# Graph layer: three or four of 25 tiles per chunk without a gather, chunks written out, two columns per bitwise instruction

### What is the reference?

```python
h = jnp.maximum(_layernorm(x, axis=-1), 0.0)          # x: 12,500 nodes x 64
out = jnp.concatenate([h[src], edge_attr], axis=1)    # 400,000 edges, sorted by dst
out = selu(out @ W1a + b1a) @ W1b + b1b
summed = segment_sum(out, dst, 12500); counts = segment_sum(ones, dst, 12500)
mean = summed / jnp.maximum(counts, 1.0)[:, None]
h2 = jnp.concatenate([h, mean, u[batch]], axis=1)     # batch is all zeros
result = x + selu(h2 @ W2a + b2a) @ W2b + b2b
```

### What does the change do?

Even chunks make three tiles without a gather, odd chunks four (22 or 21 gathers are left). VectorE fills 176 or 236 columns, two per instruction: `((-1, 0) & a) ^ b` gives `a ^ b` and `b`; `choose_halves` undoes the first with one more XOR over all pairs, after a copy of the second ones. ScalarE fills 160 or 228. The loops over chunks are written out for all engines; SyncE, not ScalarE, stores the finished nodes; the gather's indices have four buffers; and ScalarE's wait on `cols_ok` moves from ahead of its exp to ahead of its fill.

```diff
-LEFT_TILES = ((2, 4), (4, 4))
+LEFT_TILES = (((2, 4), (3, 4), (4, 4)), ((1, 4), (2, 4), (3, 4), (4, 4)))
-DVE_TURNS = (20, 16, 16, 16, 20)
-ACT_TURNS = (24, 24, 24, 24, 24)
+DVE_TURNS = ((40, 36, 32, 32, 36), (48, 48, 48, 48, 44))
+ACT_TURNS = ((40, 36, 36, 28, 20), (52, 52, 48, 44, 32))
...
-        idx = [sb(f"idx{b}", [128, CHUNK_TILES], I32) for b in range(2)]
+        idx = [sb(f"idx{b}", [128, CHUNK_TILES], I32) for b in range(4)]
...
@@ SyncE
+            def store_nodes(m):
+                sp.dma_start(out[m * M:(m + 1) * M, :], o_st[:, m % 2, :]).then_inc(o_out[m % 2], 16)
...
+            for c in range(2, CHUNKS):
+                step(c)
@@ GpSimd
-            with pool.Fori(0, (CHUNKS - 5) // 2) as i:
-                gather_chunk(i * 2 + 4, 0, i + 3)
-                gather_chunk(i * 2 + 5, 1, i + 3)
+            for c in range(2, CHUNKS):
+                gather_chunk(c)
@@ ScalarE
+            def fill(c, par, q):
+                if q == 0:
+                    act.wait_ge(list_in[par], (c + 1) // 2 * 48)
+                    act.sem_inc(fill_step, 1)
+                    if c >= RAW:
+                        act.wait_ge(cols_ok, c - 1)
+                        act.sem_inc(fill_step, 1)
...
-                node_store(m, par, nd, o_out[par])
...
-            with act.Fori(0, (CHUNKS - 3) // 2) as i:
-                turn[0] = i
-                chunk(i * 2 + 2, 0)
-                chunk(i * 2 + 3, 1)
+            for c in range(2, CHUNKS):
+                chunk(c, c % 2, fills=c + 1 < CHUNKS)
@@ VectorE
+            link(nc.vector.memset(both_ps[:, 0:1], -1))
+            link(nc.vector.memset(both_ps[:, 1:2], 0))
...
-                    for e, value in zip(range(e0, e0 + n), listed):
-                        k = e - DVE_COLS[0]
-                        last = nc.vector.tensor_reduce(out=dve_ps[:, k:k + 1], in_=pairs[:, held_at(value, PAIRS_AT, NODES // 2)],
-                                                       op=ALU.add, axis=AX.X)
+                    for e in range(0, n, 2):
+                        k = e0 + e - DVE_COLS[par][0]
+                        a, b = (pairs_i[:, held_at(value, PAIRS_AT, NODES // 2)] for value in listed[e:e + 2])
+                        last = nc.vector.tensor_scalar(dve_ps[par][:, k:k + 2].bitcast(I32), both_ps, a, b,
+                                                       ALU.bitwise_and, ALU.bitwise_xor)
...
+                link(nc.vector.tensor_copy(second, mixed[:, :, 1]))
+                link(nc.vector.tensor_tensor(mixed[:, :, 0], mixed[:, :, 0], second, ALU.bitwise_xor))
...
-                    if fills:
-                        dve.wait_ge(cols_ok, c - 1)
-                        dve.sem_inc(cols_step, 1)
```

More of the change, by code:

```diff
@@ L65 @@
 NODE_Y = 128
-LEFT_TILES = ((2, 4), (4, 4))
-LEFT = len(LEFT_TILES) * TILE
+LEFT_TILES = (((2, 4), (3, 4), (4, 4)), ((1, 4), (2, 4), (3, 4), (4, 4)))
 ROWS = 48
-ROWS_AT = LEFT - ROWS
-DVE_COLS = range(0, 88)
-ACT_COLS = range(88, ROWS_AT)
-DVE_TURNS = (20, 16, 16, 16, 20)
-ACT_TURNS = (24, 24, 24, 24, 24)
-assert sum(DVE_TURNS) == len(DVE_COLS) and sum(ACT_TURNS) == len(ACT_COLS)
+COLS = [len(tiles) * TILE - ROWS for tiles in LEFT_TILES]
+COLS_MAX = max(COLS)
+LEFT = COLS_MAX + ROWS
+DVE_TURNS = ((40, 36, 32, 32, 36), (48, 48, 48, 48, 44))
+ACT_TURNS = ((40, 36, 36, 28, 20), (52, 52, 48, 44, 32))
+DVE_COLS = [range(0, sum(turns)) for turns in DVE_TURNS]
+ACT_COLS = [range(sum(turns), n) for turns, n in zip(DVE_TURNS, COLS)]
+assert all(sum(turns) == len(which) for turns, which in zip(ACT_TURNS, ACT_COLS))
+DVE_MAX = max(map(len, DVE_COLS))
+ACT_MAX = max(map(len, ACT_COLS))
 ROUND = 8388608.0
@@ L78 @@
 M = NODES // CHUNKS
-GATHERS = [GT - sum(g == q for g, _ in LEFT_TILES) for q in range(CG)]
-LAST_GATHERS = GATHERS[CG - 1]
+GATHERS = [[GT - sum(g == q for g, _ in tiles) for q in range(CG)] for tiles in LEFT_TILES]
+LAST_GATHERS = [of_group[CG - 1] for of_group in GATHERS]
 assert M * CHUNKS == NODES and M <= 128
@@ L86, in build @@
     row_dram = nc.dram_tensor("row_of", (CHUNKS, ROWS), I32, kind="Internal").ap()
-    pair_dram = nc.dram_tensor("pair_of", (CHUNKS, LEFT), I32, kind="Internal").ap()
-    half_dram = nc.dram_tensor("half_of", (2, CHUNKS, LEFT), F32, kind="Internal").ap()
+    pair_dram = nc.dram_tensor("pair_of", (CHUNKS, COLS_MAX), I32, kind="Internal").ap()
+    half_dram = nc.dram_tensor("half_of", (2, CHUNKS, COLS_MAX), F32, kind="Internal").ap()
     h_dram = nc.dram_tensor("normed", (NODES, D), F32, kind="Internal").ap()
@@ L118, in build @@
         W_dup = sb("W_dup", [128, D])
-        cols = sb("cols", [128, 2, LEFT])
+        cols = sb("cols", [128, 2, max(map(len, LEFT_TILES)) * TILE])
         row = [sb(f"row{b}", [1, ROWS], I32) for b in range(2)]
+        seconds = sb("seconds", [128, DVE_MAX // 2], I32)
         mid = sb("mid", [128, 1])
@@ L159, in build @@
         spare = (TILES + GROUPS + 3) // 4 * 4
[L160 to L168, removed]
+        half = x_sb[:, spare:spare + 2 * COLS_MAX].rearrange("p (b e) -> p b e", b=2)
+        pair_at = spare + 2 * COLS_MAX
+        pair = [x_sb[0:1, pair_at + b * (COLS_MAX):pair_at + (b + 1) * (COLS_MAX)].bitcast(I32) for b in range(2)]
+        assert COLS_MAX % 8 == 0 and pair_at + 2 * (COLS_MAX) <= NT * D
+        window_at = sq[0:1, :, :, :].rearrange("p b t d -> p (b t d)")[:, 0:8 * CHUNKS].bitcast(I32)
+        scratch = hot[0:CHUNKS, :, :, :].rearrange("p q t w -> p (q t w)")
+        left = scratch[:, 0:LEFT].bitcast(I32)
+        pair_of = left[:, 0:COLS_MAX]
+        row_of = scratch[:, LEFT:LEFT + ROWS].bitcast(I32)
+        whole = Z[0:CHUNKS, :, :].rearrange("p b d -> p (b d)")[:, 0:COLS_MAX]
+        even = whole
+        odd = E[0:CHUNKS, :, :].rearrange("p b d -> p (b d)")[:, 0:COLS_MAX]
         late_mask = x_sb[:, TILES:TILES + GROUPS]
@@ L186, in build @@
         iota_ps = ps[:, 5, 0:WIN]
-        dve_ps = ps[:, 5, BANK - len(DVE_COLS):BANK]
-        act_ps = ps[:, 3, 0:len(ACT_COLS)]
+        pairs_i = pairs[:, :].bitcast(I32)
+        both_ps = ps[:, 5, WIN:WIN + 2].bitcast(I32)
+        dve_ps = [ps[:, 5, BANK - (b + 1) * DVE_MAX:BANK - b * DVE_MAX] for b in range(2)]
+        act_ps = [ps[:, 3, 0:ACT_MAX]] * 2
         due_ps = ps[:, 5, WIN + 2 * LT:WIN + 2 * LT + CHUNKS]
@@ L242, in build @@
         cols_step = sem("cols_step")
+        fill_step = sem("fill_step")
         dve_filled = sem("dve_filled")
@@ L248, in build @@
         ea_in = [sem(f"ea_in{b}") for b in range(2)]
-        idx_in = [sem(f"idx_in{b}") for b in range(2)]
+        idx_in = [sem(f"idx_in{b}") for b in range(4)]
         raw_in = [sem(f"raw_in{b}") for b in range(len(RAW_TILES))]
@@ L344, in _, with load_idx, gathered @@
         def _(sp):
-            def load_idx(c, par):
-                sp.dma_start(idx[par][:, :], src_t[:, bass.ds(c * CHUNK_TILES, CHUNK_TILES)]).then_inc(idx_in[par], 16)
+            def load_idx(c):
+                if c >= 4:
+                    for signal, count in gathered(c - 4):
+                        sp.wait_ge(signal, count)
+                        sp.sem_inc(rows_step, 1)
+                sp.dma_start(idx[c % 4][:, :], src_t[:, c * CHUNK_TILES:(c + 1) * CHUNK_TILES]).then_inc(idx_in[c % 4], 16)
+            def gathered(c):
+                if c < RAW:
+                    return [(raw_in[j], 16 * RAW_TILES[j]) for j in range(len(RAW_TILES))
+                            if raw_first[j] < (c + 1) * CHUNK_TILES]
+                return [(g_in[c % 2 * CG + CG - 1], c // 2 * (16 * LAST_GATHERS[c % 2]))]
             def load_edges(c, par):
@@ L354, in load_nodes @@
                     sp.dma_start(hx[:, par, j, :], t[bass.ds(m * M, M), :]).then_inc(signal, 16)
+            def store_nodes(m):
+                sp.dma_start(out[m * M:(m + 1) * M, :], o_st[:, m % 2, :]).then_inc(o_out[m % 2], 16)
             def load_lists(c, par):
-                sp.dma_start(pair[par][:, 0:ROWS_AT], pair_dram[bass.ds(c, 1), 0:ROWS_AT]).then_inc(list_in[par], 16)
+                sp.dma_start(pair[par][:, 0:COLS[par]], pair_dram[bass.ds(c, 1), 0:COLS[par]]).then_inc(list_in[par], 16)
                 for j in range(2):
-                    sp.dma_start(half[j * D:(j + 1) * D, par, 0:ROWS_AT],
-                                 half_dram[j, bass.ds(c, 1), 0:ROWS_AT].broadcast_to((D, ROWS_AT))
+                    sp.dma_start(half[j * D:(j + 1) * D, par, 0:COLS[par]],
+                                 half_dram[j, bass.ds(c, 1), 0:COLS[par]].broadcast_to((D, COLS[par]))
                                  ).then_inc(list_in[par], 16)
@@ L366, in fetch_rows @@
             def fetch_rows(par):
-                s = par * CG + LEFT_TILES[-1][0]
-                t = LEFT_TILES[-1][1]
+                q, t = LEFT_TILES[par][-1]
+                s = par * CG + q
                 for r0, n in runs(range(ROWS)):
@@ L378, in _ @@
             P_flat = P_dram.rearrange("(o n) d -> o (n d)", o=1)
-            load_idx(0, 0)
+            load_idx(0)
```

(168 more changed lines are left out.)

### Where does the old version spend its time?

The page is one execution under the profiler, slowest core; times in us unless marked ns, Lnnn a source line. Parts: engine busy times, 40 slices in busy tenths (PEclk is TensorE's granted clock), DMA queues, the critical chain, the costliest instruction groups (busy, mean ns, idle before and its releaser), DMA issues.

```text
span 3645.1 us, 89270 instructions
## 1 busy us (share of the span) xinstructions
PE 2414.8 (66%) x14225; PEld 2337.7 (64%) x14225; DVE 1766.9 (48%) x14540; ACT 2107.7 (58%) x16618; POOL 2717.4 (75%) x2887
## 2 busy tenths in 40 slices
PE   5876666666666666666666766666666666766666
PEld 4876666666666666666666666666666666666665
DVE  6554544444544444444444544445444444444443
ACT  5665655555655555555555655555555555655554
POOL 6577777777777777777777777777777777777775
PEclk9555555555555555555555555555555555555555
DMA  7333323233323333322333323333333332333331
GB/s 177 65 63 70 61 60 60 60 70 61 61 60 60 61 70 61 60 60 60 66 63 64 61 61 61 61 70 62 61 61 61 71 62 61 61 61 64 66 64 34
DMA packets 197752, 236.65 MB, mean 65 GB/s; under 512 B 125011, under 2 KB 141378, under 8 KB 189445
## 3 DMA queue, kind: packets, MB, share of 16 engines
q1 hardware_dynamic: 91386, 136.38, 17.2%
q0 software_dynamic: 92128, 94.52, 14.0%
q10 hardware_dynamic: 14058, 4.23, 0.6%
HBM read 224.89 MB, written 9.98 MB: 64 GB/s over the span
## 4 chain that ended last, share of the span: by engine, by line
POOL 68%; issue 23%; DMA 2%; SPq 2%; DVE 1%; PE 1%; POOLq 1%; ACT 0%; DVEq 0%; ACTq 0%
POOL G L484 68%; DMA G<-message_table,idx 1%; SPq L375 1%; POOLq L506 1%; PE ps L1071 1%; DMA W_pair<-W1a 0%; DVEq L868 0%; SPq L370 0%; DMA message_table<-G 0%; POOLq L507 0%; DVE ps L873 0%; PE ps L1117 0%; DVE Z L912 0%; POOLq L515 0%; ACT sq L545 0%
## 5 line engine op out<-in xcount | busy, mean ns | idle before, releaser
L484 POOL DMA_INDIRECT G<-message_table,idx x2829 | 2669.1, 943 | 889.6 <-issue 856.9
L631 ACT COPY ps<-pairs 128x1 f32 x14760 | 1406.2, 152 | 783.1 <-issue 782.7
L1103 PE MATMUL ps<-hot,S 128*65 128x32 f32 x6250 | 794.7, 294 | 1165.4 <-DVE acc L891 1157.0
L1103 PEld LDWEIGHTS ps<-hot,S 128*65 128x65 f32 x6250 | 741.5, 228 | 1235.1 <-DVE S L921 1234.8
L1117 PE MATMUL ps<-W_edge,ea 65*128 65x64 f32 x6250 | 1450.2, 419 | 0.9 <-DVE flag L994 0.5
L1117 PEld LDWEIGHTS ps<-W_edge,ea 65*128 65x128 f32 x6250 | 1402.1, 332 | 1.2 <-DVE flag L994 0.6
L873 DVE TENSOR_REDUCE ps<-pairs 128x1 f32 x10824 | 720.7, 152 | 548.1 <-issue 545.3
L912 DVE TENSOR_TENSOR Z<-G,ps 128x320 f32<-128x320 f32 x615 | 298.8, 486 | 964.3 <-DMA G<-message_table,idx 933.4
L644 ACT ACTIVATE E<-Z,ln_alpha 128x320 f32<-128x320 f32 x625 | 350.8, 561 | 700.0 <-DVE Z L912 504.5
L921 DVE SCALAR_TENSOR_TENSOR S<-E,ps 128x320 f32<-128x320 f32 x625 | 298.5, 478 | 9.6 <-ACT ps L645 9.6
L901 DVE TENSOR_TENSOR hot<-ps,dstl 128x160 f32<-128x160 f32 x625 | 200.0, 320 | 193.3 <-issue 190.0
(11 more groups left out here) (109 smaller groups left out, 784.6 us busy)
## 6 DMA issues: line engine op xcount, KB each, us to landing
ea<-edge_t SPq DMA_DIRECT2D x125, 800.0 KB
G<-message_table SPq DMA_DIRECT2D x5904, 0.2 KB
G<-message_table,idx POOLq DMA_INDIRECT x2829
x_sb<-half_of SPq DMA_DIRECT2D x246, 52.0 KB
hx<-normed SPq DMA_DIRECT2D x125, 25.0 KB
hx<-x SPq DMA_DIRECT2D x125, 25.0 KB
out<-o_st ACTq DMA_DIRECT2D x125, 25.0 KB
idx<-src_t SPq DMA_DIRECT2D x125, 12.5 KB
```

What stands on the lines that cost most here:

```text
L484: pool.indirect_dma_start(dst_rows, None, table, bass.IndirectOffsetOnAxis(idx[par][:, tile:tile + 1], 0)).then_inc(signal, 16)
L631: last = nc.scalar.copy(act_ps[:, k:k + 1], pairs[:, held_at(value, PAIRS_AT, NODES // 2)])
L1103: last = mm(agg_ps, S[:, pq, t, :], hot[:, pq, t, :], start=(t == 0), stop=(t == GT - 1))
```

### How fast was the old version?

| | |
|---|---|
| median of 3 runs | 3,644.24 us |
| profiled execution | 3,646.92 us, span 3,645.1 us |
| busy GpSimd (POOL) | 2,717.4 us (75%) |
| busy TensorE (PE) | 2,414.8 us (66%) |
| busy ScalarE (ACT) | 2,107.7 us (58%) |
| busy VectorE (DVE) | 1,766.9 us (48%) |
| chain that ended last | POOL 68%, issue 23%, DMA 2% |
| DMA instruction queue | 173 packets, 1.41 MB |

### What was predicted before the run?

GpSimd's gathers bounded the kernel; 229 us fewer would give about 3,415 us, but three engines nearly level, ScalarE in front, and hand-overs gave about 27.8 us per chunk, 3,530 us. Predicted 3,520 us, range 3,415 to 3,710 us.

### Faster or slower?

The kernel now needs 9.4% more time.

The changed kernel takes 3,984.27 us (median of 4 runs, 3,981.89 to 3,984.91): 1.0936 times the time before, 95% interval [1.0917, 1.0955]. It was forecast faster, at 3,520 us; it is 341 us slower than the kernel before, whose median with a fourth run is 3,642.93 us.

A forecast was written before the change was run, and what follows sets the result against it.

The forecast's parts named there:

- a scalar per partition: In VectorE's fill instruction: each scalar read per partition seems to add about 60 ns (284 ns against 221 ns).
- 67 to 130 ns: VectorE's two-column fill: the time put for one instruction, on average 103 issued for 206 columns.
- 7 to 13 us: VectorE's two-column fill instructions: their forecast time, within 21 to 28 us for VectorE in all.
- The prediction's own way to slower: VectorE's two-scalar instruction takes about 190 ns, unoverlapped: 35 us per chunk, not 28.7; slower in all had chance 0.29.
- its milder form: The milder of the ways to slower was said to end near 3,740 us; slower in all had chance 0.29.
- 8.4 + 0.7 us: VectorE besides columns and loads: 8.4 us of other work, plus about 0.7 us for choosing halves.
- Ten register loads: VectorE's register loads ahead of its fills, forecast to take 5 to 6 us.
- The forecast of 229 us off GpSimd's chain: GpSimd: 184 fewer gathers at 1.246 us each, giving about 3,415 us if nothing else took over.
- 27 to 29 us per chunk: ScalarE: 18.5 us of columns, 5.6 us other work and 3 to 5 us of loads; expected in front.
- The 3 to 5 us for its loads: ScalarE: register loads ahead of column runs, about 0.48 us idle each, 10.5 times per chunk, less if some hide.
- its store stall: ScalarE: the store that held it 4.5 us per chunk leaves it, which makes its added columns possible at all.

### Why was the prediction wrong?

**The main cause.** VectorE's new instruction starts only every 187 ns, because each of its two per-partition scalars adds 60 ns. With 103 of these instructions per chunk VectorE needs 19.8 us for its columns, 31.25 us in all, and sets the time, where GpSimd's gathers allow 26.9 us: that is the chunk of the run in which the instruction reads no scalar, and GpSimd is mostly the bound there. With VectorE's columns again one per reduce, no XOR, and all else of the change kept, the kernel took 3,566.88 us: 417 us less than the changed kernel, and 0.9786 times the kernel before (interval [0.977, 0.9802]).

**The step that failed.** The prediction read that a scalar per partition "seems to add about 60 ns", from 284 ns against 221 ns of two other instructions. The number held, by some luck, since it came from the durations of two instructions of different kinds. It then put the instruction at 67 to 130 ns, the reduce's spacing with at most one such cost on top, though the instruction has two scalars. Both counted, its own numbers give 67 + 2 x 60 = 187 ns, what was measured, and 103 x 0.187 = 19.3 us where the sum had 7 to 13 us. The prediction's own way to slower named about 190 ns, unoverlapped, and 35 us of VectorE per chunk. The 190 ns came true; the 35 us were 31.25 us, because the loads and the rest cost less than was put. This way was held to be the unlikely case (slower 0.29, and a range that ended at 3,710 us, short even of the 3,740 us named for its milder form), when it was what its own rows said. The spacing by number of scalars, from the timelines; the kernels of the first three rows differ only in this instruction's operands, and without a scalar the address loads are gone too:

| VectorE's fill instruction | start to start | one lasts |
|---|---|---|
| 128x2 bitwise, two scalars (as changed) | 187 ns | 279 ns |
| 128x2 bitwise, one scalar and an immediate | 128 ns | 217 ns |
| 128x2 bitwise, two immediates | 67 ns | 156 ns |
| 128x1 reduce, no scalar | 61 ns | 152 ns |

Two columns for 187 ns are dearer than two reduces at 61 ns each. The pairing bought nothing: it halved the number of instructions and tripled the price of one. The copy and the XOR that undo it cost another 257 + 274 ns per chunk, the mean over both lists.

The Trainium skill, Vector Engine (DVE) Microarchitecture Reference, section 5.2 (Measured stream behaviour on trn2), gives about 75 ns per instruction plus 1.04 ns per element of a lane. The rows of 61 and 67 ns, without scalars, lie a little below that; the section prices no scalar, and by it the changed instruction would have cost about 77 ns (an estimate from its two figures), where 187 ns were measured.

**The other terms of VectorE.** Everything besides columns and loads was put at 8.4 + 0.7 us and measured 8.0 us. Ten register loads were put at 5 to 6 us; they leave 3.4 us idle in the changed kernel, and 6.6 us with the reduces. So what they cost depends on what they follow. From 1,000 to 3,000 us all of the idle time before the changed kernel's fills stands ahead of the first run of a turn (a turn is two runs of up to 24 columns, each with its own load), none ahead of the second, whose load hides behind the first run's slow instructions. With reduces 206 of the 474.6 us stand ahead of second runs.

**The gathers.** The forecast of 229 us off GpSimd's chain, down to about 3,415 us, was right as a bound. With both operands of VectorE's instructions immediates, so that VectorE reads no column and loads no address, the kernel took 3,407.35 us in a single run and GpSimd was again 54% of the chain. In the changed kernel GpSimd's work is as much shorter, but it waits instead: its idle time before its gathers is 1,359.1 us, against 889.6 us before, and from 1,000 to 3,000 us 302.7 us of it end with VectorE's `Z`, which frees a slot.

**ScalarE.** It was put in front, at 27 to 29 us per chunk. In the changed kernel it is not the bound, with 0% of the chain, but it is not far from it. With one scalar per instruction it had the largest share of the chain, 34% against VectorE's 33%, at 27.3 us per chunk. In the run with immediates the same 194 columns per chunk fit into 26.9 us, of which it waited 1.2 us for `Z`, so its own need there is about 25.7 us, a little under the forecast. The 3 to 5 us for its loads are neither confirmed nor refuted: the idle time ahead of its fills was 191.3 us / 74.4 = 2.6 us per chunk in that run and 303.4 us / 64 = 4.7 us in the changed kernel (both from 1,000 to 3,000 us), and it can also hold waits that the profile does not show. That its store stall had to go for this was argued; no run put the store back.

**Writing the chunks out.** With the chunks written out and the store, ScalarE's wait and the index buffers as changed, but two tiles per chunk and columns by reduce, the kernel took 3,625.22 us, 0.9945 times the kernel before (interval [0.9929, 0.9962]). So the longer program is no cost here. It fetched more instructions: 408 packets (3.34 MB) on the instruction queue against 173 (1.41 MB). The Trainium skill, Runtime: NRT & Kernel Launch, "Instruction fetch mechanics", says that crossing a block of a long program is mostly hidden; this run agrees, since the longer program was not slower.

### What carries over to other kernels?

Price a small instruction by its start-to-start time and count every per-partition scalar in it: here each added 60 ns to 67 ns, so one instruction with two scalars lost to two plain ones. When several engines are nearly level, a term that is uncertain by a factor of two or three is the whole forecast: work out each end from the rows, and give the bad end its due chance if the rows point there. And an engine that is given more work off the chain should first be checked at its new busy time per stage, since it can take over the chain and turn the gain into waits of the engine that was relieved.

### What did the runs show of the hardware?

A scalar at a register-held address costs VectorE 60 ns that does not overlap with the instruction before it: 67, 128 and 187 ns from start to start with none, one and two. The duration of one grows with them, 156, 217 and 279 ns. An address in a register alone does not cost this, since the reduces, at 61 ns, read at such addresses too; a scalar at a fixed address was not tested. A bitwise integer instruction of 128x2 on PSUM, without scalars, costs about as much as an fp32 reduce of one column (67 ns against 61 ns). A register load of up to 24 addresses leaves VectorE idle for 0.66 us on average ahead of reduces (811.6 us in 1,230 runs), 0.49 us ahead of instructions at 128 ns (606.4 us in as many) and 0.34 us ahead of those at 187 ns (416.0 us in as many).
